# Attention and ternary layer on one core: out-projections moved to odd steps, and the last pair's normalising, rounding and biases rearranged

## The chip, the cores and the metric

One Trainium2 chip, one of its cores. The metric is the device time of one execution in microseconds, the median of several runs. TensorE, VectorE, ScalarE, POOL (GpSimd) and SyncE (here only a queue of DMAs) each run their own instruction stream and meet at semaphores.

## The reference, cut to what matters

```python
# x: (1, 2048, 128); 16 heads of 64; Wq, Wk, Wv: (128, 1024); Wo: (1024, 128)
n = layernorm(x)
q, k, v = heads(n @ Wq), heads(n @ Wk), heads(n @ Wv)
attn = softmax(causal(q @ k.T / 8))            # per head, 2048 x 2048
x = x + merge(attn @ v) @ Wo + bo
n = layernorm(x)
x_int = clip(round(n / scale), -127, 127)
out = x + (x_int * scale) @ (ternary_weight - 1).T + bias
```

All of it is float32.

## The kernel before, in words

The 16 heads are worked in eight pairs (A and B, 64 rows each). A pair is cut into four blocks of 512 queries; block b has 4(b+1) tiles of 128 keys, so a pair has 40 units (b, j). All loops are unrolled into steps. `all_steps` (L503) gives every engine the same list, 40 steps per pair from step 8 on, so that the steps 40 to 47 of one pair are units 0 to 7 of the next.

On TensorE (L849) a step u does three things. It computes the scores of unit u, four fp32r matmuls into one of two double banks of PSUM (L758). It computes two items: products of q and k rows, in the other order, 40 items ahead, from which VectorE takes row maxima (L742, L1068). In even steps it also computes the values of units u-2 and u-1, f32 products of 64 columns per head that run side by side (L777). In odd steps the items come first, then the scores; in even steps the scores, the items, the values. At the end of a step stands at most one event.

ScalarE takes the exponential of each unit's scores (L918) into a ring of five buffers. POOL masks the diagonal tiles (L1349) and adds the probabilities up for the row sums (L1360); for blocks 2 and 3 VectorE adds head B's half (L1091). Exp of a unit waits until the unit five before it is added up.

The events come from a table written by hand, `EVENTS` (L95) for pairs 1 to 7 and `FIRST_EVENTS` (L86) for pair 0: step number, kind, which pair it belongs to (0 this one, 1 the next, -1 the one before), block. All use one bank of PSUM, `misc`, so each waits until the one before has been drained (L490).

- k and q: the next pair's projections, three fp32r matmuls (L646 to L648). ScalarE copies the high part to `stage` (L880), VectorE the low part (L994), and SP's queue places both with six or four DMAs (L537).
- v: six fp32r matmuls of 256 columns (L659 to L661), for two pairs at once, so only every other pair has them. ScalarE copies them out.
- shift: a turn of the row maxima (L689); ScalarE negates it and SP puts it into the extra row of q (L559).
- sum: the row sums by a matmul with ones (L693). VectorE turns, inverts and spreads them and divides, into `o_norm` (L1048 to L1066), in the next step.
- out: the out-projection, an f32 product of 512 columns (L716); VectorE adds it to `yT` (L1010). In the last pair it is eight f32 matmuls of `yT` (L702) and eight of `o_norm` (L709), and VectorE adds to x (L1157).

VectorE takes the drain of a step's event at the beginning of the next step, before that step's items (L1257). SP asks for the weights of the pair after next at the k event of block 0 (L614), and POOL splits them into high and low parts in step 31 (L1418), after all q events of the pair before them.

The last pair also carries the second layer, block by block. `LAST_WORK` (L111) is VectorE's: measure (mean and variance of the rows), invert (the reciprocal root), round (times 1/scale, plus a large constant), limit and join or both as clip (L1188 to L1205), and the bias (L1207). `LAST_ROOTS` (L110) and `LAST_HELP` (L117) are ScalarE's: the square root, which needs another table than exp, so that each stands between two table loads, and the normalising of a block (L910). `LAST_EVENTS` (L104) are TensorE's: qturn, four f32 turns of the rounded block (L728), and prod, the product with the ternary weights (L735); heads is the out-projection of the last block, head by head (L673), with the sums from L804. SP stores each finished block (L611).

```python
item, item, scores                 # odd step, then its event
scores, item, item, values, values # even step, then its event
```

## Time and profile before

| | us |
|---|---|
| median of 3 runs | 874.36 |
| lowest and highest | 873.0, 876.28 |
| the profiled execution | 872.55 |
| its span, first to last instruction | 870.7 |
| TensorE busy in the span | 840.3 (97%) |
| VectorE, POOL, ScalarE busy | 710.4, 499.9, 385.5 |
| mean granted clock of TensorE | 0.984 of full speed |

TensorE is busy without a break from some 60 us on; the pairs last about 101 us each. The chain of work that ended last is 86% TensorE's. The end of a matmul is modelled and lies after the start of the next, so costs are read from start to start. Step 8 of the last pair begins at about 765 us. A releaser in brackets is the instruction that ended an engine's idle time.

### The profile page before, as it was taken

How to read it: one execution, taken by the hardware profiler on the slowest of the kernel's cores; microseconds unless marked ns; L12 is line 12 of the kernel's file. 1: busy time of each engine (PE TensorE's matmuls, PEld its weight loads, DVE VectorE, ACT ScalarE, POOL GpSimd, SP SyncE). 2: the span in 40 equal slices, each digit the busy share in tenths (PEclk: the TensorE clock that was granted, in tenths of full speed). 3: DMA queues.
4: the chain of work that ended last, by engine and by line, in shares of the span. 5: the costliest groups of instructions: out<-in, count | busy, mean ns of one | idle time of the engine just before them, and what ended most of it. 6: DMA issues, size and time to landing. Idle time of an engine off the chain costs nothing.

```text
span 870.7 us, 13076 instructions
## 1 busy us (share of the span) xinstructions
PE 840.3 (97%) x3945; PEld 504.6 (58%) x3945; DVE 710.4 (82%) x1703; ACT 385.5 (44%) x564; POOL 499.9 (57%) x474
## 2 busy tenths in 40 slices
PE   4899999999999999999999999999999999999995
PEld 3555555556556565556565665556655665555454
DVE  7877998787976989778887889778887799767887
ACT  4544444344444443444443444444434444344662
POOL 5756547744566457564466546674465655673561
PEclk9999999999999999999999999999999999999995
DMA  3214350333205341243303342053112434020001
GB/s 88 49 26 110 76 146 14 72 87 83 47 14 119 73 115 38 62 94 74 74 13 72 86 104 83 14 126 89 42 33 49 101 73 122 13 74 2 0 13 37
DMA packets 40278, 56.69 MB, mean 65 GB/s; under 512 B 6928, under 2 KB 17168, under 8 KB 39696
## 3 DMA queue, kind: packets, MB, share of 16 engines
q1 hardware_dynamic: 40208, 55.86, 26.5%
q8 instruction: 31, 0.51, 0.3%
q14 instruction: 39, 0.32, 0.1%
HBM read 4.33 MB, written 1.05 MB: 6 GB/s over the span
## 4 chain that ended last, share of the span: by engine, by line
PE 86%; DVE 8%; issue 3%; POOL 2%; ACT 0%; DMA 0%; ACTq 0%; DVEq 0%; POOLq 0%
PE o_ps L791 27%; PE max L754 16%; PE st L770 13%; PE st L773 13%; PE misc L716 3%; PE misc L693 3%; PE misc L646 2%; PE misc L648 2%; PE misc L647 2%; POOL acc L1382 1%; PE misc L659 1%; DVE acc L1106 1%; PE misc L661 1%; PE misc L660 1%; DVE part_max L1075 1%
## 5 line engine op out<-in xcount | busy, mean ns | idle before, releaser
L1382 POOL TENSOR_TENSOR acc<-acc,probs 128x512 f32<-128x512 f32 (+5 forms) x256 | 342.5, 1338 | 196.3 <-ACT probs L926 181.1
L926 ACT ACTIVATE probs<-st 128x1024 f32<-128x1024 f32 (+1 forms) x320 | 280.8, 895 | 366.5 <-PE st L773 361.9
L1075 DVE TENSOR_REDUCE part_max<-max 128x1 f32<-128x512 f32 x384 | 253.6, 681 | 41.9 <-PE max L754 41.0
L791 PE MATMUL o_ps<-probs,v 128*64 128x512 f32 (+3 forms) x1280 | 271.2, 543 | 2.8 <-POOL probs L1357 2.7
L1106 DVE TENSOR_TENSOR acc<-acc,probs 128x512 f32<-128x512 f32 (+1 forms) x192 | 164.7, 858 | 2.1 <-POOL probs L1357 1.1
L791 PEld LDWEIGHTS o_ps<-probs,v 128*64 128x64 f32 x1280 | 76.7, 136 | 127.3 <-issue 84.6
L1378 POOL TENSOR_TENSOR acc<-probs 128x512 f32<-128x512 f32 (+2 forms) x32 | 54.1, 1691 | 92.7 <-ACT probs L926 92.7
L1080 DVE TENSOR_REDUCE part_max<-max 128x1 f32<-128x256 f32 (+1 forms) x188 | 76.4, 406 | 14.8 <-PE max L754 13.5
L1357 POOL TENSOR_SCALAR_AFFINE_SELECT probs<-probs 128x256 f32<-128x256 f32 x128 | 60.6, 474 | 47.3 <-ACT probs L926 46.2
L994 DVE TENSOR_TENSOR stage<-misc,stage 128x512 fp32r<-128x512 f32 x56 | 38.7, 691 | 43.9 <-ACT stage L880 43.1
L1081 DVE CUSTOM_DVE_ANT_0 junk<-max,mask_qk 128x128 f32<-128x128 f32 x252 | 70.5, 280 | 4.7 <-PE max L754 4.7
L770 PE MATMUL st<-qx_1a,kx_1a 128*128 128x512 f32 (+2 forms) x160 | 60.6, 379 | 0.0
L770 PE MATMUL st<-qx_0a,kx_0a 128*128 128x512 f32 (+2 forms) x160 | 59.4, 371 | 0.0
L770 PE MATMUL st<-qx_1b,kx_1b 128*128 128x512 f32 (+2 forms) x160 | 58.5, 366 | 0.0
L770 PE MATMUL st<-qx_0b,kx_0b 128*128 128x512 f32 (+2 forms) x160 | 58.1, 363 | 0.0
L754 PE MATMUL max<-kx_0b,qx_0b 128*128 128x512 f32 (+2 forms) x158 | 53.8, 417 | 0.7 <-DVE part_max L1075 0.2
L754 PE MATMUL max<-kx_1b,qx_1b 128*128 128x512 f32 (+2 forms) x160 | 53.4, 414 | 0.9 <-DVE part_max L1075 0.8
L754 PE MATMUL max<-kx_0a,qx_0a 128*128 128x512 f32 (+2 forms) x158 | 52.2, 405 | 1.1 <-DVE part_max L1075 0.3
L754 PE MATMUL max<-kx_1a,qx_1a 128*128 128x512 f32 (+2 forms) x160 | 51.4, 401 | 0.0
L1050 DVE STREAM_TRANSPOSE recip<-misc 128x512 f32<-128x512 f32 x31 | 22.2, 716 | 25.6 <-PE misc L694 25.6
L754 PEld LDWEIGHTS max<-kx_1b,qx_1b 128*128 128x128 f32 x160 | 28.0, 188 | 25.8 <-issue 11.0
L754 PEld LDWEIGHTS max<-kx_0b,qx_0b 128*128 128x128 f32 x158 | 28.1, 188 | 24.9 <-issue 12.5
(203 smaller groups left out, 1268.4 us busy)
## 6 DMA issues: line engine op xcount, KB each, us to landing
kx_1a<-stage SPq DMA_DIRECT2D x32, 128.0 KB, 2.3
kx_1b<-stage SPq DMA_DIRECT2D x32, 128.0 KB, 2.3
qx_1a<-stage SPq DMA_DIRECT2D x32, 128.0 KB, 2.2
qx_1b<-stage SPq DMA_DIRECT2D x32, 128.0 KB, 2.3
v<-xn SPq DMA_DIRECT2D x4, 1024.0 KB, 4.6
kx_0a<-stage SPq DMA_DIRECT2D x24, 128.0 KB, 2.3
kx_0b<-stage SPq DMA_DIRECT2D x24, 128.0 KB, 2.3
qx_0a<-stage SPq DMA_DIRECT2D x24, 128.0 KB, 2.3
```

The lines of the kernel that those rows point to most:

```text
L754: pe.matmul(to[:, 0:w], qx[pair.parity][h][:, BLOCK * b + P * r:BLOCK * b + P * (r + 1)], kx[pair.parity][h][:, BLOCK * ch:BLOCK * ch + w] ...
L770: pe.matmul(to[:, c0:BLOCK], kx[pair.parity][h][:, keys], qx[pair.parity][h][:, BLOCK * b + c0:BLOCK * (b + 1)], start=True, stop=False, s ...
L773: mm = pe.matmul(to[:, c0:BLOCK], ky[pair.parity][h][:, keys], qy[b % 2][h][:, c0:BLOCK], start=False, stop=True, skip_group_check=True)
L791: mm = pe.matmul(o_ps[HEAD * h:HEAD * (h + 1), c0:BLOCK], v_sb[pair.parity][:, j, HEAD * h:HEAD * (h + 1)], probs[u % RING][:, h, c0:BLOCK ...
L926: act.activation(probs[u % RING][:, :, c0:BLOCK], st_ps[u % 2][:, :, c0:BLOCK], ACT.Exp, scale=SCALE).then_inc(probs_done, 1)
L1075: dve.tensor_reduce(part_max[:, b, row, ch:ch + 1], logits[:, :], AX.X, ALU.max).then_inc(max_taken, 1)
L1080: dve.tensor_reduce(part_max[:, b, row, b:b + 1], logits[:, 0:P * r], AX.X, ALU.max)
L1081: dve.tensor_tensor_reduce(out=junk[row % 2][:, :], in0=logits[:, P * r:P * (r + 1)], in1=mask_qk[:, :], scale=1.0, scalar=LOWEST, op0=ALU ...
L1106: dve.tensor_tensor(to[:, c0:BLOCK], to[:, c0:BLOCK], probs[u % RING][:, B, c0:BLOCK], ALU.add).then_inc(acc_shared, 1)
L1357: pool.affine_select(out=tile, in_=tile, compare_op=ALU.is_ge, fill=0.0, base=0, pattern=[[0, 2], [1, P]], channel_multiplier=-1).then_inc ...
L1378: pool.tensor_tensor(to[:, :, c0:BLOCK], probs[(u - 1) % RING][:, heads, c0:BLOCK], probs[u % RING][:, heads, c0:BLOCK], ALU.add).then_inc ...
L1382: pool.tensor_tensor(to[:, :, c0:BLOCK], to[:, :, c0:BLOCK], probs[u % RING][:, heads, c0:BLOCK], ALU.add).then_inc(acc_pool, 1)
```

## The change

The tables of events change: out-projections go from steps 4, 12, 18, 30 to 5, 9, 17, 31; k from 5, 9, 17, 25 to 1, 13, 23, 29; q from 11, 13, 19, 29 to 11, 19, 25, 33; v from 1, 10, 16, 20, 22, 24, 28, 33 to 10, 12, 16, 18, 20, 22, 28, 34; one shift from 31 to 30. Sums stay. The last pair has a table of its own, with the same places and its block 2 out in step 30. SP asks for Wo at the q event of block 0 (step 11) and for the other weights still at the k event of block 0, now step 1.

In the last pair the root of block 0 is taken together with that of block 1, its measuring, inverting, normalising, rounding and clipping come 5 to 10 steps later, and its qturn and prod in steps 31 and 32. Block 2's limiting leaves step 38 and is done with the join in step 41. The heads of B are scaled on ScalarE and then added. The last block is rounded and clipped in two halves, the second half's first two operations on POOL, and POOL adds the biases of blocks 2 and 3 at the end. The diff, cut to its core (the rest declares semaphores, the helpers that address the rows, and a column of zeros):

```diff
 EVENTS = {
-    1: ("v", 0, 6), 2: ("sum", -1, 3), 4: ("out", -1, 3), 5: ("k", 1, 0), 6: ("sum", 0, 0), 8: ("shift", 0, 2),
-    9: ("k", 1, 1), 10: ("v", 0, 7), 11: ("q", 1, 0), 12: ("out", 0, 0), 13: ("q", 1, 1), 14: ("sum", 0, 1),
-    16: ("v", 1, 0), 17: ("k", 1, 2), 18: ("out", 0, 1), 19: ("q", 1, 2), 20: ("v", 1, 1), 21: ("shift", 0, 3),
-    22: ("v", 1, 2), 24: ("v", 1, 3), 25: ("k", 1, 3), 26: ("sum", 0, 2), 28: ("v", 1, 4),
-    29: ("q", 1, 3), 30: ("out", 0, 2), 31: ("shift", 1, 0), 32: ("shift", 1, 1), 33: ("v", 1, 5),
+    1: ("k", 1, 0), 2: ("sum", -1, 3), 5: ("out", -1, 3), 6: ("sum", 0, 0), 8: ("shift", 0, 2), 9: ("out", 0, 0),
+    10: ("v", 0, 6), 11: ("q", 1, 0), 12: ("v", 0, 7), 13: ("k", 1, 1), 14: ("sum", 0, 1), 16: ("v", 1, 0),
+    17: ("out", 0, 1), 18: ("v", 1, 1), 19: ("q", 1, 1), 20: ("v", 1, 2), 21: ("shift", 0, 3), 22: ("v", 1, 3),
+    23: ("k", 1, 2), 25: ("q", 1, 2), 26: ("sum", 0, 2), 28: ("v", 1, 4), 29: ("k", 1, 3), 30: ("shift", 1, 0),
+    31: ("out", 0, 2), 32: ("shift", 1, 1), 33: ("q", 1, 3), 34: ("v", 1, 5),
 }
 
 
+FINAL_EVENTS = {
+    2: ("sum", -1, 3), 5: ("out", -1, 3), 6: ("sum", 0, 0), 8: ("shift", 0, 2), 9: ("out", 0, 0), 10: ("v", 0, 6),
+    12: ("v", 0, 7), 14: ("sum", 0, 1), 17: ("out", 0, 1), 21: ("shift", 0, 3), 26: ("sum", 0, 2), 30: ("out", 0, 2),
+}
+
+
 LAST_EVENTS = {
-    27: ("qturn", 0, 0), 28: ("prod", 0, 0), 34: ("xturn", 0, 3), 35: ("qturn", 0, 1), 36: ("prod", 0, 1),
+    31: ("qturn", 0, 0), 32: ("prod", 0, 0), 34: ("xturn", 0, 3), 35: ("qturn", 0, 1), 36: ("prod", 0, 1),
     41: ("heads", 0, 3), 42: ("qturn", 0, 2), 48: ("prod", 0, 2), 49: ("qturn", 0, 3),
     50: ("prod", 0, 3),
 }
 
-LAST_ROOTS = {18: (0,), 26: (1,), 34: (2,), 45: (3,)}
+LAST_ROOTS = {26: (0, 1), 34: (2,), 45: (3,)}
 LAST_WORK = {
-    16: ("measure", 0), 19: ("invert", 0), 21: ("measure", 1), 22: ("round", 0), 24: ("clip", 0), 27: ("invert", 1),
-    29: ("round", 1), 31: ("measure", 2), 32: ("clip", 1), 35: ("invert", 2), 38: ("round and limit", 2), 41: ("join", 2),
-    43: ("measure", 3), 44: ("bias", 2), 46: ("invert", 3), 47: ("round", 3), 48: ("clip", 3),
-    50: ("bias", 3),
+    21: ("measure", 0), 22: ("measure", 1), 27: ("invert", 0), 29: ("round", 0), 30: ("clip", 0), 31: ("round", 1),
+    32: ("clip", 1), 33: ("measure", 2), 35: ("invert", 2), 38: ("round", 2), 41: ("clip", 2),
+    43: ("measure", 3), 46: ("invert", 3), 47: ("round", 3), 48: ("clip", 3),
 }
 LAST_HELP = {
-    20: ("normalise", 0), 28: ("normalise", 1), 37: ("normalise", 2), 41: ("root set", 3), 46: ("normalise", 3),
+    28: ("normalise", 0), 30: ("normalise", 1), 37: ("normalise", 2), 41: ("root set", 3), 46: ("normalise", 3),
 }
...
-    table = FIRST_EVENTS if now.is_first else EVENTS
+    table = FIRST_EVENTS if now.is_first else FINAL_EVENTS if now.is_last else EVENTS
...
+        def rounded(eng, ts):
+
+            return eng.tensor_scalar(block_rows(ts), block_rows(ts), per_scale[:, :], ROUND, ALU.mult, ALU.add)
+
+        def unscaled(eng, ts):
+
+            at = P * (ts[0] % PER_BLOCK)
+            return eng.tensor_scalar(unclipped[:, at:at + P * len(ts)], block_rows(ts), ROUND, scale_used[:, :],
+                                     ALU.subtract, ALU.mult)
+
+        def add_block_bias(eng, b):
+
+            x2 = x_sb[:, PER_BLOCK * b:PER_BLOCK * (b + 1), :]
+            bias = fbias_sb[:, :].rearrange("p (o d) -> p o d", o=1).to_broadcast((P, PER_BLOCK, DIM))
+            return eng.tensor_tensor(x2, x2, bias, ALU.add)
...
-                        if kind == "k" and arg == 0:
+                        if kind == "q" and arg == 0:
 
 
                             load_wo(of)
-                            if (of + 1).exists:
-                                load_qkv(of + 1)
+                        elif arg == 0 and (of + 1).exists:
+                            load_qkv(of + 1)
...
-                    pe.wait_ge(quant_done, arg + 1)
-                    for to, at in last_banks(kind, arg):
+                    for n, (to, at) in enumerate(last_banks(kind, arg)):
+                        pe.wait_ge(quant_done, arg + n + 1)
...
+                elif kind == "heads":
+                    act.wait_ge(filled["out"], BLOCKS * PAIRS - 1)
+                    act.wait_ge(rec_done, BLOCKS * PAIRS)
+                    for n, (bank_of, h, rs) in enumerate(head_banks()):
+                        if h == A:
+                            continue
+                        act.wait_ge(filled["heads"], n + 1)
+                        for r in rs:
+                            ins = act.activation(o_norm[:, P * r:P * (r + 1)], bank_of[:, P * r:P * (r + 1)], ACT.Identity,
+                                                 bias=zero[:, :], scale=rec[:, PER_BLOCK * h + r:PER_BLOCK * h + r + 1])
+                    ins.then_inc(heads_b, 1)
...
-                    link(dve.reciprocal(rec[:, 0:2 * PER_BLOCK], st_ps[0][:, 0, 0:2 * PER_BLOCK]))
+                    dve.reciprocal(rec[:, 0:2 * PER_BLOCK], st_ps[0][:, 0, 0:2 * PER_BLOCK]).then_inc(rec_done, 1)
+                    dve.wait_ge(rec_done, BLOCKS * PAIRS)
                     dve.wait_ge(drained["xturn"], 1)
                     for n, (bank_of, h, rs) in enumerate(head_banks()):
+                        if h == B:
+                            continue
                         dve.wait_ge(filled["heads"], n + 1)
                         for r in rs:
                             x_t = x_sb[:, PER_BLOCK * arg + r, :]
                             ins = dve.scalar_tensor_tensor(out=x_t, in0=bank_of[:, P * r:P * (r + 1)],
                                                            scalar=rec[:, PER_BLOCK * h + r:PER_BLOCK * h + r + 1],
                                                            in1=x_t, op0=ALU.mult, op1=ALU.add)
-                        if n < 3:
-                            link(ins)
-                    ins.then_inc(drained["out"], 1)
+                    link(ins)
+                    ts = slice(PER_BLOCK * arg, PER_BLOCK * (arg + 1))
+                    dve.wait_ge(heads_b, 1)
+                    dve.tensor_tensor(x_sb[:, ts, :], x_sb[:, ts, :], o_norm.rearrange("p (t d) -> p t d", d=DIM),
+                                      ALU.add).then_inc(drained["out"], 1)
...
+                    if arg >= BLOCKS - 2:
+                        dve.wait_ge(biased, arg - 1)
...
                 own = [t for t in ts if t not in helped_tiles(b)]
-
-                def added(ts):
-                    x = xn[:, ts[0]:ts[-1] + 1, :].rearrange("p t d -> p (t d)")
-                    return dve.tensor_scalar(x, x, per_scale[:, :], ROUND, ALU.mult, ALU.add)
-
                 if own:
                     link(normalise(dve, own))
-                    added(own)
-                dve.wait_ge(xn_helped, b + 1)
-                added(helped_tiles(b)).then_inc(round_done, 1)
+                    rounded(dve, own).then_inc(round_done, 1)
+                else:
+                    dve.wait_ge(xn_helped, b + 1)
+                    rounded(dve, ts).then_inc(round_done, 1)
                 dve.wait_ge(round_done, b + 1)
 
-            def limit(b):
-                ts = block_tiles(b)
-                xq = xn[:, ts.start:ts.stop, :].rearrange("p t d -> p (t d)")
-                link(dve.tensor_scalar(unclipped[:, :], xq, ROUND, scale_used[:, :], ALU.subtract, ALU.mult))
-                link(dve.tensor_scalar(above[:, :], unclipped[:, :], 0.0, top[:, :], ALU.max, ALU.min))
-
-            def join(b):
+            def clip(b):
+                halves = (0, 2) if b == BLOCKS - 1 else (0,)
                 if b >= 2:
                     dve.wait_ge(filled["qturn"], b - 1)
                 else:
                     dve.wait_ge(w_done, PAIRS)
-                ins = dve.scalar_tensor_tensor(out=quant[b % 2][:, :], in0=unclipped[:, :], scalar=0.0, in1=above[:, :],
-                                               op0=ALU.min, op1=ALU.add)
-                if b < BLOCKS - 1:
-                    link(ins)
-                    ins = dve.tensor_scalar(quant[b % 2][:, :], quant[b % 2][:, :], bottom[:, :], None, ALU.max)
-                ins.then_inc(quant_done, 1)
-                dve.wait_ge(quant_done, b + 1)
+                for n, r in enumerate(halves):
+                    ts = range(PER_BLOCK * b + r, PER_BLOCK * (b + 1) - (2 if len(halves) > 1 and not n else 0))
+                    at = slice(P * r, P * r + P * len(ts))
+                    if n:
+                        dve.wait_ge(half_unclipped, 1)
+                    else:
+                        link(unscaled(dve, ts))
+                    link(dve.tensor_scalar(above[:, at], unclipped[:, at], 0.0, top[:, :], ALU.max, ALU.min))
+                    ins = dve.scalar_tensor_tensor(out=quant[b % 2][:, at], in0=unclipped[:, at], scalar=0.0,
+                                                   in1=above[:, at], op0=ALU.min, op1=ALU.add)
+                    if b < BLOCKS - 1:
+                        link(ins)
+                        ins = dve.tensor_scalar(quant[b % 2][:, :], quant[b % 2][:, :], bottom[:, :], None, ALU.max)
+                    ins.then_inc(quant_done, 1)
+                    dve.wait_ge(quant_done, b + n + 1)
 
...
+            pool.wait_ge(small_in, 16 * 4)
+            pool.wait_ge(limits_ready, 1)
+            pool.wait_ge(xn_helped, BLOCKS - 1)
+            pool.wait_ge(filled["heads"], len(head_banks()))
+            add_block_bias(pool, BLOCKS - 2).then_inc(biased, 1)
+            pool.wait_ge(xn_helped, BLOCKS)
+            link(rounded(pool, helped_tiles(BLOCKS - 1)))
+            unscaled(pool, helped_tiles(BLOCKS - 1)).then_inc(half_unclipped, 1)
+            pool.wait_ge(half_unclipped, 1)
+            pool.wait_ge(round_done, BLOCKS)
+            add_block_bias(pool, BLOCKS - 1).then_inc(biased, 1)
```

## Rows read from the trace of the kernel before

**Rows 1.** the stretch 360 to 460 us: length, then busy us of each engine
```profile
360.00:460.00 100.00, 100.00 (x482) 60.96 (x481) 79.70 (x188) 44.56 (x68) 56.68 (x53) 1.00 0.28 66
```

**Rows 2.** what TensorE waited for: us in total, times, longest
```profile
PE misc L716 <- DVE o_norm L1066: 2.6, 7, 0.4
```

**Rows 3.** order of time, TensorE, an out in an even step: start, us, instruction
```profile
395.70 1.94 PE L791 MATMUL o_ps<-probs,v 128*64 128x512 f32 x8
397.56 1.12 PE L716 MATMUL misc<-o_norm,wo 128*128 128x512 f32 x2
398.99 0.39 PE L770 MATMUL st<-qx_1a,kx_1a 128*128 128x512 f32 x1
```

**Rows 4.** order of time, TensorE, an f32 turn between scores
```profile
821.86 0.39 PE L773 MATMUL st<-qy_1b,ky_1b 128*128 128x512 f32 x1
822.09 0.60 PE L728 MATMUL max<-ident,v 128*128 128x128 f32 x4
822.44 0.48 PE L770 MATMUL st<-qx_1a,kx_1a 128*128 128x512 f32 x1
```

**Rows 5.** DMA issues: count, KB each, median us to landing
```profile
kx_1a<-stage SPq DMA_DIRECT2D x32, 128.0 KB, 2.3
```

**Rows 6.** order of time, POOL, unit 35 of pair 3
```profile
443.71 1.27 POOL L1382 TENSOR_TENSOR acc<-acc,probs 128x512 f32<-128x512 f32 x1 [2.54 <-ACT probs L926]
```

**Rows 7.** order of time, TensorE, last pair, items of step 18
```profile
798.03 1.04 PE L754 MATMUL max<-kx_1b,qx_1b 128*128 128x512 f32 x2 [0.81 <-DVE part_max L1075]
```

**Rows 8.** order of time, ScalarE, last pair: root and normalise of block 0
```profile
798.31 1.28 ACT L907 ACT_TABLE_LOAD   x1
799.92 1.28 ACT L926 ACT_TABLE_LOAD   x1
808.67 1.65 ACT L914 ACTIVATE xn<-x_sb,drift,inv 128x128 f32<-128x128 f32 x4 [2.38 <-DVE drift L1169]
```

**Rows 9.** TensorE in order of time, then two stretches (the fraction near the end is the granted clock)
```profile
811.54 1.42 PE L791 MATMUL o_ps<-probs,v 128*64 128x384 f32 x4 [1.96 <-POOL probs L1357]
...
811.50:815.20 3.70, 3.66 (x12) 2.21 (x12) 2.85 (x4) 0.52 (x2) 3.15 (x5) 0.54 0.00 1
852.60:870.00 17.40, 10.26 (x48) 8.72 (x48) 12.63 (x40) 2.22 (x6) 0.00 (x0) 0.50 0.11 31
```

**Rows 10.** order of time, TensorE, then ScalarE, last pair, steps 28 to 30
```profile
825.42 1.16 PE L735 MATMUL max<-twT,v 128*128 128x128 f32 x8
828.35 1.94 PE L791 MATMUL o_ps<-probs,v 128*64 128x512 f32 x8
...
827.79 1.91 ACT L926 ACTIVATE probs<-st 128x1024 f32<-128x1024 f32 x2
```

**Rows 11.** order of time, VectorE, last pair: clips of blocks 0 and 1
```profile
815.26 0.69 DVE L1191 TENSOR_SCALAR v<-xn,columns 128x512 f32<-128x512 f32 x1
...
817.75 0.69 DVE L1211 TENSOR_TENSOR x_sb<-x_sb,fbias_sb 128x512 f32<-128x512 f32 x1
...
832.31 0.69 DVE L1157 TENSOR_TENSOR x_sb<-misc,x_sb 128x512 f32<-128x512 f32 x1 [1.61 <-PE misc L709]
...
836.09 1.51 DVE L1191 TENSOR_SCALAR v<-xn,columns 128x512 f32<-128x512 f32 x1
...
840.30 1.66 DVE L1211 TENSOR_TENSOR x_sb<-x_sb,fbias_sb 128x512 f32<-128x512 f32 x1
841.99 1.49 DVE L1106 TENSOR_TENSOR acc<-acc,probs 128x512 f32<-128x512 f32 x2
```

**Rows 12.** order of time, ScalarE, exps of steps 33 and 34
```profile
837.15 1.94 ACT L926 ACTIVATE probs<-st 128x1024 f32<-128x1024 f32 x2 [1.97 <-PE st L773]
```

**Rows 13.** order of time, TensorE, values of units 34 and 35 and last sums
```profile
842.70 1.94 PE L791 MATMUL o_ps<-probs,v 128*64 128x512 f32 x8
...
852.69 1.87 PE L804 MATMUL st<-ones,acc 128*128 128x1 f32 x8 [0.78 <-DVE acc L1106]
```

**Rows 14.** line L396 of the whole run: ns min/median/max, first and last start
```profile
L396 POOL TENSOR_SCALAR xn<-x_sb,mean_var,inv x8: 792/796/806, 16.0 to 21.6; 128x128 f32<-128x128 f32 x8
```

More of the change, by code:

```diff
@@ L272, in build @@
         fix = sb("fix", [P, TILES])
-        columns = sb("columns", [P, 8])
+        columns = sb("columns", [P, 9])
         drift = sb("drift", [P, TILES])
-        eps, bo_sb, scale_sb, scale_used, per_scale, warm, top, bottom = (columns[:, n:n + 1] for n in range(8))
+        eps, bo_sb, scale_sb, scale_used, per_scale, warm, top, bottom, zero = (columns[:, n:n + 1] for n in range(9))
         fbias_sb = sb("fbias_sb", [P, DIM])
@@ L312, in build @@
         round_done = sem("round_done")
+        half_unclipped = sem("half_unclipped")
+        heads_b = sem("heads_b")
+        biased = sem("biased")
+        limits_ready = sem("limits_ready")
         filled = {k: sem(f"filled_{k}") for k in PER_PAIR}
@@ L362, in acc_ready, with block_rows @@
             wait(eng, acc_pool, pair.count(ACC_POOL_PAIR, ACC_POOL0[b] + ACC_POOL[b]))
+        def block_rows(ts):
+            return xn[:, ts[0]:ts[-1] + 1, :].rearrange("p t d -> p (t d)")
+        def rounded(eng, ts):
[8 more added lines that the diff above has]
+            return eng.tensor_tensor(x2, x2, bias, ALU.add)
         def head_banks():
@@ L1198, in join @@
                     dve.wait_ge(w_done, PAIRS)
-                ins = dve.scalar_tensor_tensor(out=quant[b % 2][:, :], in0=unclipped[:, :], scalar=0.0, in1=above[:, :],
-                                               op0=ALU.min, op1=ALU.add)
-                if b < BLOCKS - 1:
-                    link(ins)
-                    ins = dve.tensor_scalar(quant[b % 2][:, :], quant[b % 2][:, :], bottom[:, :], None, ALU.max)
-                ins.then_inc(quant_done, 1)
-                dve.wait_ge(quant_done, b + 1)
+                for n, r in enumerate(halves):
[13 more added lines that the diff above has]
+                    dve.wait_ge(quant_done, b + n + 1)
             def add_bias(b):
-                ts = block_tiles(b)
-                x2 = x_sb[:, ts.start:ts.stop, :]
-                bias = fbias_sb[:, :].rearrange("p (o d) -> p o d", o=1).to_broadcast((P, PER_BLOCK, DIM))
-                link(dve.tensor_tensor(x2, x2, bias, ALU.add))
+                link(add_block_bias(dve, b))
             dve.memset(eps[:, :], EPS / 4)
@@ L1215, in _ @@
             link(dve.memset(part_max[:, :, :, :], LOWEST))
+            dve.memset(zero[:, :], 0.0)
             dve.memset(warm[:, :], 0.0).then_inc(dconsts, 1)
@@ L1253, in _ @@
             link(dve.tensor_scalar(top[:, :], scale_used[:, :], QB, 1e4, ALU.mult, ALU.min))
-            link(dve.tensor_scalar(bottom[:, :], top[:, :], -1.0, None, ALU.mult))
+            dve.tensor_scalar(bottom[:, :], top[:, :], -1.0, None, ALU.mult).then_inc(limits_ready, 1)
+            dve.wait_ge(limits_ready, 1)
             dve.wait_ge(consts, 5)
@@ L1288, in step @@
                     elif work == "clip":
-                        limit(b)
-                        join(b)
+                        clip(b)
                         if b < BLOCKS - 2:
                             add_bias(b)
-                    elif work == "round and limit":
-                        round_off(b)
-                        limit(b)
-                    elif work == "join":
-                        join(b)
-                    elif work == "bias":
-                        add_bias(b)
             all_steps(step)
```

## The prediction

> **What bounds the kernel now.** I read four views in order: the stretches, TensorE's waits, the order of time inside two steps, and the last pair.
>
> The stretches first. In a middle pair TensorE is busy for all of its 100 us, while VectorE has some 80 and ScalarE 45 [rows 1]. So between the ends only TensorE's own stream counts: a moved event is worth what it costs inside that stream, plus any wait it makes or removes. TensorE's waits list one that comes seven times, once per pair boundary: the out-projection L716 waits 0.37 us for `o_norm` [rows 2]. It is the out-projection in step 4, two short steps after its sum.
>
> The last pair is another matter. VectorE's reciprocal-root work and ScalarE's table loads stand in the queues that also serve the scores, and TensorE waits for them.
>
> **The change, part by part.**
>
> *Events, pairs 1 to 7.* k and q were in odd steps already and stay in odd ones, so TensorE's share is the same. What changes place in kind: four out-projections per pair go from even to odd steps, two v events and one shift from odd to even. In an even step the out stands between the values and the items; values (397.56 less 395.70 = 1.86), out and two items take 3.29 us [rows 3]. Less the values, two items at the 0.23 that a 512-column fp32r matmul takes from start to start (821.86 to 822.09) [rows 4] and 0.1 for changing over, an out costs 0.86. In an odd step it stands between two groups of scores. The nearest row is the f32 turn L728 in the last pair, which has just that place. It starts 0.23 after the score before it, the normal spacing, and the first score after it lasts 0.48 where its neighbour has 0.39 [rows 4]. So entering costs nothing and leaving 0.09. 28 outs by 0.09 is +2.5 us. Ends: -0.1 each (VectorE's drain of the out no longer stands ahead of the two reductions that TensorE's next items wait for), -2.8, and +0.2 each, were entering to cost the same again, +5.6. I take +2.5, by the nearest row.
>
> The wait goes: the sum stays in step 2, the out moves to 5, and one more step's scores and items lie between: 7 x 0.37 = -2.6 us [rows 2].
>
> What hides the rest. The queue of SP issues the placements of k and q, four or six DMAs each, which land in 2.3 us [rows 5]; the tightest is now q of block 1, placed from step 19 and used by items in step 24, over 10 us. Weights for the next pair are asked for in step 1, those of Wo in step 11, both a dozen steps ahead. If that cover were gone, an item would wait up to 2.3 us per pair. On POOL, the split of step 31 now waits for the q of step 33 instead of 29: up to two steps with the sums of units 32 to 34 queued behind. POOL catches up in an idle stretch, 2.54 us of it ahead of unit 35 alone [rows 6]; exp of unit 37 is the first to wait for such a sum, so I cost it at nothing; without the cover it is about one sum, 1.3 us a pair. Moving v and shift costs nothing. Sum of this part: -0.1.
>
> *Last pair, early.* The measuring of block 0 in step 16 sits ahead of VectorE's reductions, and TensorE's next item stood 0.81 us for one of them [rows 7]. In step 21 there are no items left. I take -1.0, as the second item of that pair was late too. Then ScalarE: root 0 takes two table loads, 798.31 to 801.20, and normalise 0 holds it from 808.67, after 2.38 us of waiting for VectorE [rows 8]. Exp queues behind, the mask on POOL behind exp, and TensorE waits 1.96 us for it; then the granted clock is at half for about 3.4 us, 0.54 in the mean [rows 9], which costs another 1.7. All of that leaves this place: root 0 joins root 1 in step 26, normalise 0 goes to 28. -3.7. Together -4.7; bounds -3 (the clock falls anyway) and -5.7.
>
> The Trainium skill (ScalarE: Activation LUTs, What ACT_TABLE_LOAD costs) has each switch of table at about 2.66 us with its drain. These rows show 2.89 for two loads and a root, so less than that; by the page the merged root would be worth some 5.3 us of ScalarE instead of 2.9. It changes no term, as ScalarE's time there is paid in waits that I have taken from TensorE.
>
> *Last pair, middle.* Here the work lands again, and now with less room. (a) The qturn and prod of block 0 leave steps 27 and 28, so TensorE reaches the values of unit 29 earlier, by some 1.4 us (a turn is 0.35, 822.09 to 822.44 [rows 4], a prod 1.16 with its modelled end) than the 828.35 + 0.93 of before, while exp 29 still starts when the normalising ends, 827.79, and takes 0.96 [rows 10]. TensorE waits about +0.9. (b) Clip 0 (step 30) is due one step later on TensorE (qturn, step 31), where it had three steps. A clip took 2.5 us (815.26 to 817.75) and 4.2 us (836.09 to 840.30) [rows 11]; the out of step 30 (1.9 us) covers most: +0.5, between 0 and 1.5. (c) Measure 2 (step 33) now stands behind both clips, both biases and both roundings, and ScalarE takes root 2 in step 34. Before, ScalarE was through exp of step 34 at 839.1, and VectorE came to the sum of step 32 only at 841.99 [rows 11, 12]. VectorE now has in addition clip 0, 2.5 to 4.2, its bias, 0.7 to 1.7, and a round, about 0.5; less 1.61 of idle that it had at 832.31 [rows 11]. So it finishes measure 2 at about 845, and ScalarE, at 839.1 plus 1.4 of (a) and (b), stands for some 4.5 us, then for 2.9 of loads: exp 35 ends near 849. TensorE wants it at 842.70 + 0.9 + 1.4 = 845.0 [rows 13]. +3.5, less than the 4 of that sum since VectorE's slow cases thin out when TensorE and POOL stand; ends 0 (VectorE at its quick durations throughout) and +6. (d) Half of a second fall of the clock of 1.7: +0.9. Together +5.8.
>
> *The end.* Before, round and limit of block 2 kept VectorE from the last sums, and TensorE waited 0.78 for them [rows 13]; now only the round is ahead: -0.7. Heads split between VectorE and ScalarE, block 3 in halves: earlier turns of the first half. Against it POOL does two tiles' rounding: its normalising took 0.80 a tile [rows 14], so two passes of two tiles are up to 3.2 us, where VectorE's own way was under 1.5; the biases of POOL come beside VectorE's clip. I take +0.2 for all of this, ends -1.5 and +1.5.
>
> The Trainium skill speaks against this part: SBUF — State Buffer, Who interferes with whom, says that VectorE and GpSimd share one pair of ports under an exclusive lock. The rows agree as far as they go: the same clip has 2.5 us where POOL is idle and 4.2 beside its sums [rows 11].
>
> Sum: -0.1 - 4.7 + 5.8 - 0.5 = +0.5. The profiled execution took 872.55 us (span 870.7 and 1.85 around it), so 873.0 in its terms; the median of the three runs is 1.8 above it, 874.36, and in its terms that is **874.9 us**, no difference. A measurement of this kernel can tell about 0.5% (4.4 us) from no change.
>
> **Rivals.**
>
> 1. *VectorE keeps up.* Before, it worked the middle of the last pair with idle stretches, and its clip can be 2.5 us. Then (b), (c) and (d) are nothing, (a) stays: -0.1 - 4.7 + 0.9 - 0.5 = -4.4; with outs at their lower end -9.7. Centre 868.5. For it: quick durations; against: VectorE was 3 us behind ScalarE at 842 with less to do [rows 11, 12]. Chance 0.25.
>
> 2. *Slower: the clock doesn't come back.* Before, the granted clock was at 1.2 GHz for one short stretch at 811.5 and again for the whole end [rows 9]. The mechanism's place is the wait at the values of unit 35: TensorE idles there for 3.5 us, the clock falls, and the thin steps that follow keep it low up to the last sums at 852.69, which in the kernel before ran at full clock: the values at 842.70 last 1.94 like those at 395.70 [rows 3, 13]. Some 7 us of TensorE work at half speed instead of the 0.9 of (d): +6, so 881. It decides if the wait in (c) exceeds the 1.96 us that brought the fall before. Chance 0.12.
>
> 3. *Outs cost 0.2 in odd steps.* Then 28 x 0.11 more, +3.1: 878.0. For it: the nearest row is a turn and no product of 512 columns. Chance 0.13.
>
> 4. *The early stall isn't cured*, so that the change does not do that part: the diagonal masks still come late without normalise 0. +3.7: 878.6. Little speaks for it, as other pairs pass there without a wait. It shares its chance with my forecast's upper side, 0.05.
>
> **How the numbers follow.** My forecast has 0.45. Faster by over 0.5% (below 870.0) is most of rival 1 and a tip of the forecast: 0.24. Slower (above 878.7): rival 2 and parts of 3 and 4: 0.17. The rest, 0.59, lies between. The range goes from rival 1's centre to just short of rival 2: 868.0 to 879.5.
>
> **What the changed profile would show.** Right: no wait of L716 for `o_norm`; the first score after an odd out longer by 0.09; middle pairs within 1 us of before; no TensorE wait and no half clock around 811; root 2 on ScalarE idle for measure 2 some microseconds, and TensorE waiting for probs at the values of unit 35. Wrong: VectorE at measure 2 before ScalarE is through exp 34; middle pairs that differ by over 2 us; half clock from 845 to the end.

## The result, and the profile after

The changed kernel takes 882.92 us (median of 4 runs, 882.41 to 883.2), the kernel before 873.68 (4 runs, 872.35 to 876.28): a ratio of 1.0101, 95% interval 1.0076 to 1.0127. It is slower by 1.0%, clear of the interval, and outside the range of the prediction. The profiled execution took 883.11 us, with a span of 881.4 against 870.7.

**Where the time went.** From the values of one even step to those of the next, start to start, the two traces can be laid side by side; "step 30" below is the stretch from the values of step 30 to those of step 32, so it holds the event of step 31 too. The values of step 8 of the last pair start at 772.8 us before and at 782.4 after: 9.6 us are lost by then, and only some 1.1 us behind it. Of the 9.6, boundaries between pairs hold most. The stretch that answers to [rows 1]:

```profile
360.00:460.00 100.00, 99.03 (x472) 60.17 (x470) 79.02 (x189) 45.93 (x68) 54.11 (x53) 1.00 0.27 63
```

TensorE was busy for all of it before and now has gaps. What it waited for most from 60 us to the last pair (us in total, times, longest):

```profile
PE max L783 <- DVE part_max L1122: 7.0, 11, 0.9
```

The wait for `o_norm` [rows 2] is gone as forecast. In its place is one that the kernel before hardly had (0.3 us in that stretch): the items L783 wait 7.0 us for VectorE's reductions. One of the seven boundaries in order of time, VectorE, then TensorE:

```profile
564.27 0.72 DVE L1097 STREAM_TRANSPOSE recip<-misc 128x512 f32<-128x512 f32 x1 [0.94 <-PE misc L723]
564.91 0.66 DVE L1122 TENSOR_REDUCE part_max<-max 128x1 f32<-128x512 f32 x1
565.48 0.23 DVE L1101 RECIPROCAL rec<-recip 128x16 f32<-128x16 f32 x1
565.64 0.49 DVE L1127 TENSOR_REDUCE part_max<-max 128x1 f32<-128x384 f32 x1
...
566.47 0.72 DVE L1105 STREAM_TRANSPOSE misc<-rec 128x512 f32<-128x512 f32 x1
...
567.22 0.69 DVE L1113 TENSOR_TENSOR o_norm<-o_raw,misc 128x512 f32<-128x512 f32 x1
567.83 1.97 DVE L1122 TENSOR_REDUCE part_max<-max 128x1 f32<-128x512 f32 x3
```

```profile
566.82 0.87 PE L820 MATMUL o_ps<-probs,v 128*64 128x256 f32 x8
...
568.57 0.98 PE L783 MATMUL max<-kx_1a,qx_1a 128*128 128x512 f32 x2 [0.87 <-DVE part_max L1122]
...
570.31 1.02 PE L745 MATMUL misc<-o_norm,wo 128*128 128x512 f32 x2
```

The sum of step 2 gives VectorE two turns, a reciprocal and a division (2.4 us), which stand among and ahead of the reductions of the items. An item needs the bank that a reduction empties. The first reduction behind the division starts at 567.83 and lets the items of step 5 go at 568.57. Before, the out-projection stood in just that gap. The same boundary in the kernel before, VectorE, then TensorE and the weight load of the item behind the out:

```profile
561.08 1.28 DVE L1075 TENSOR_REDUCE part_max<-max 128x1 f32<-128x512 f32 x2
...
561.30 1.10 PE L716 MATMUL misc<-o_norm,wo 128*128 128x512 f32 x2 [0.37 <-DVE o_norm L1066]
561.81 0.19 PEld L754 LDWEIGHTS max<-kx_1a,qx_1a 128*128 128x128 f32 x1 [0.24 <-DVE part_max L1075]
561.84 0.96 PE L754 MATMUL max<-kx_1a,qx_1a 128*128 128x512 f32 x2
```

The out waited 0.37 us for the division and ran. The item behind it shows no wait of its own, but its weight load does, for the reduction of 561.08: without the out the item would have started at 561.8 as well. The out filled a hole that was there anyway. Now the hole is empty, 0.87 us, and the out is paid in step 5.

**Even pairs lose more than odd ones**: start to start, 103.2 us became 103.6 in odd pairs and 99.0 became 101.5 in even ones (those with two v events instead of six). Of the 2.1 us between the two losses 1.4 is bookkeeping: the v event of block 6 moved from step 1 to step 10 of an even pair, and so out of the stretch of the odd pair before it, 0.7 from the one to the other. Two places make up the rest and a little more. Step 30 of pair 4, VectorE, then TensorE, and the same VectorE instruction in pair 3:

```profile
532.00 1.77 DVE L1153 TENSOR_TENSOR acc<-acc,probs 128x512 f32<-128x512 f32 x1
...
535.02 1.04 PE L783 MATMUL max<-kx_1b,qx_1b 128*128 128x512 f32 x2 [0.17 <-DVE part_max L1122]
...
430.07 0.68 DVE L1153 TENSOR_TENSOR acc<-acc,probs 128x512 f32<-128x512 f32 x1
```

From step 30 to 32 it is 6.47 us instead of 5.80 in the three even pairs, and 5.70 instead of 5.81 in odd ones. The long sum is not new. The kernel before has it at the same place, with the out behind the values and no wait of the items behind the out; VectorE, then TensorE:

```profile
527.65 1.78 DVE L1106 TENSOR_TENSOR acc<-acc,probs 128x512 f32<-128x512 f32 x1
...
530.24 1.13 PE L716 MATMUL misc<-o_norm,wo 128*128 128x512 f32 x2
530.80 1.03 PE L754 MATMUL max<-kx_1b,qx_1b 128*128 128x512 f32 x2
```

So this is a second hole of the same kind. It hid an out; what stands there now is the shift, which starts at 534.58, 0.44 us ahead of the items, and they wait for a reduction all the same, while the out is paid in step 31. Step 38 has 0.36 more in pairs 2 and 4: POOL's sum stands ahead of its mask, and TensorE's weight loads for the values wait for the mask. POOL, then the weight loads:

```profile
552.51 1.28 POOL L1419 TENSOR_TENSOR acc<-acc,probs 128x512 f32<-128x512 f32 x1
...
553.75 0.86 POOL L1394 TENSOR_SCALAR_AFFINE_SELECT probs<-probs 128x256 f32<-128x256 f32 x1
...
554.66 0.20 PEld L820 LDWEIGHTS o_ps<-probs,v 128*64 128x64 f32 x4 [0.99 <-POOL probs L1394]
```

**The last pair.** TensorE has no wait from 803 to 815 us and the granted clock is 1.00 there, where it had been 0.54 [rows 9]. That time comes back later. TensorE; then ScalarE; then VectorE:

```profile
834.55 1.08 PE L820 MATMUL o_ps<-probs,v 128*64 128x512 f32 x4 [0.79 <-ACT probs L966]
...
839.73 0.63 PE L757 MATMUL max<-ident,v 128*128 128x128 f32 x4 [1.19 <-DVE v L1249]
...
853.74 1.08 PE L820 MATMUL o_ps<-probs,v 128*64 128x512 f32 x4 [1.91 <-ACT probs L966]
```

```profile
847.16 1.28 ACT L947 ACT_TABLE_LOAD   x1
851.05 0.30 ACT L947 ACTIVATE root<-mean_var,columns 128x4 f32<-128x4 f32 x1 [2.61 <-DVE mean_var L1176]
851.37 1.28 ACT L966 ACT_TABLE_LOAD   x1
852.66 1.02 ACT L966 ACTIVATE probs<-st 128x1024 f32<-128x1024 f32 x1
```

```profile
846.43 1.69 DVE L391 TENSOR_TENSOR x_sb<-x_sb,fbias_sb 128x512 f32<-128x512 f32 x1
...
849.75 0.86 DVE L1171 BATCH_NORM_STATS2 stats<-x_sb 128x6 f32<-128x128 f32 x4
850.64 0.38 DVE L1176 BATCH_NORM_AGGREGATE mean_var<-stats 128x2 f32<-128x6 f32 x4
```

The chain is the one drawn in the prediction: VectorE comes to measure 2 late, root 2 waits for it, exp 35 behind the root, TensorE behind exp. The end, TensorE, POOL and VectorE:

```profile
861.31 2.25 PE L833 MATMUL st<-ones,acc 128*128 128x1 f32 x16
...
873.02 0.66 PE L757 MATMUL max<-ident,w_raw 128*128 128x128 f32 x2 [3.44 <-DVE w_raw L1245]
875.28 0.69 PE L757 MATMUL st<-ident,w_raw 128*128 128x128 f32 x2 [1.60 <-DVE w_raw L1245]
```

```profile
871.40 0.62 POOL L379 TENSOR_SCALAR xn<-xn,columns 128x256 f32<-128x256 f32 x1 [4.23 <-ACT xn L954]
872.12 1.15 POOL L384 TENSOR_SCALAR v<-xn,columns 128x256 f32<-128x256 f32 x1
873.35 1.26 POOL L391 TENSOR_TENSOR x_sb<-x_sb,fbias_sb 128x512 f32<-128x512 f32 x1
```

```profile
873.38 1.39 DVE L1244 TENSOR_SCALAR v<-v,columns 128x256 f32<-128x256 f32 x1 [0.50 <-POOL v L384]
874.80 0.42 DVE L1245 SCALAR_TENSOR_TENSOR w_raw<-v 128x256 f32<-128x256 f32 x1
```

The last sums run without the wait of [rows 13]. But the second half's turn waits 1.60 us, and VectorE's limit of that half, 0.46 for the first half, takes 1.39, from just behind the start of POOL's bias to its end. The Trainium skill (SBUF — State Buffer, Who interferes with whom) has that in VectorE's modes with both ports, which a tensor_scalar can enter, the one of the two engines that issues first holds the shared ports for its whole instruction and the other is blocked. The rows agree to within some 0.2 us: 873.35 + 1.26 = 874.61, and VectorE's instruction, 0.35 where POOL is idle, ends at 874.77.

### The profile page after: what moved, and what is told of

Same layout as the page of the kernel before. It is cut to its first block, busy times and chain, and to the rows that moved or that the text cites. A ratio compares the mean times of both kernels' runs of the same rounds, so it can differ in the third digit from the quotient of the medians.

```text
span 881.4 us, 13075 instructions
## 1 busy us (share of the span) xinstructions
PE 843.1 (96%) x3945; PEld 503.8 (57%) x3945; DVE 704.4 (80%) x1695; ACT 388.6 (44%) x565; POOL 504.5 (57%) x478
## 4 chain that ended last, share of the span: by engine, by line
PE 78%; DVE 10%; issue 5%; POOL 4%; ACT 1%; DMA 1%; SPq 0%; DVEq 0%; ACTq 0%; POOLq 0%
PE o_ps L820 24%; PE max L783 15%; PE st L799 12%; PE st L802 12%; POOL acc L1419 3%; PE misc L722 3%; PE misc L745 3%; DVE part_max L1122 2%; PE misc L675 2%; PE misc L677 1%; PE misc L676 1%; PE misc L688 1%; DVE recip L1097 1%; DVE misc L1105 1%; PE misc L689 1%
## 5 line engine op out<-in xcount | busy, mean ns | idle before, releaser
L799 PE MATMUL st<-qx_1a,kx_1a 128*128 128x512 f32 (+2 forms) x160 | 65.3, 408 | 0.1
L799 PE MATMUL st<-qx_0a,kx_0a 128*128 128x512 f32 (+2 forms) x160 | 63.8, 399 | 0.2 <-DMA qy_1b<-shift 0.2
L783 PE MATMUL max<-kx_1a,qx_1a 128*128 128x512 f32 (+2 forms) x160 | 51.3, 396 | 4.4 <-DVE part_max L1122 4.0
L783 PE MATMUL max<-kx_0a,qx_0a 128*128 128x512 f32 (+2 forms) x158 | 51.9, 400 | 3.7 <-DVE part_max L1122 3.1
L783 PE MATMUL max<-kx_1b,qx_1b 128*128 128x512 f32 (+2 forms) x160 | 51.9, 399 | 0.7 <-DVE part_max L1122 0.5
L783 PE MATMUL max<-kx_0b,qx_0b 128*128 128x512 f32 (+2 forms) x158 | 50.5, 397 | 0.7 <-DVE part_max L1122 0.2
L783 PEld LDWEIGHTS max<-kx_1a,qx_1a 128*128 128x128 f32 x160 | 27.3, 188 | 30.5 <-DVE part_max L1122 13.4
L783 PEld LDWEIGHTS max<-kx_1b,qx_1b 128*128 128x128 f32 x160 | 27.8, 188 | 24.8 <-DVE part_max L1122 13.6
```

What stands on the lines that cost most here:

```text
L783: pe.matmul(to[:, 0:w], qx[pair.parity][h][:, BLOCK * b + P * r:BLOCK * b + P * (r + 1)], kx[pair.parity][h][:, BLOCK * ch:BLOCK * ch + w] ...
L799: pe.matmul(to[:, c0:BLOCK], kx[pair.parity][h][:, keys], qx[pair.parity][h][:, BLOCK * b + c0:BLOCK * (b + 1)], start=True, stop=False, s ...
```

## The experiments

Times are medians, with the kernel before run on the same chip (873.3 to 873.6). The ratio is to that; "less than the changed kernel" is against its 882.92.

**1 and 2. One half of the change each.** `mid_only` is the kernel before with the new `EVENTS` and the new order of weight loads for pairs 1 to 6, and the old table as `FINAL_EVENTS` for the last pair. `end_only` is the changed kernel with the old table in both names. Both need the line that chooses:

```diff
-    table = FIRST_EVENTS if now.is_first else EVENTS
+    table = FIRST_EVENTS if now.is_first else FINAL_EVENTS if now.is_last else EVENTS
```

> The kernel before with the new table of events in pairs 1 to 6 only; the last pair keeps its old table and its old end. Theory 1 (VectorE is behind after the sum of step 2, and the out in step 4 ran in time that TensorE would have waited anyway; the same, smaller, in step 30 of the even pairs): the loss is in the middle, 8 to 9 us slower than before. Theory 2 (the last pair's rearranged work loses it): within 1 us of before. Theory 3 (an out between scores costs more than one behind values): also some 8 us slower, but spread evenly over the steps 9, 17, 31 and 5 of each pair, 0.3 us each.

> The changed kernel with the old table of events everywhere, so only the last pair's roots, roundings, clips, heads and biases are as in the change. Theory 1: the middle is as before and the last pair is what the trace showed, about 1 us longer than before: 874 to 876. Theory 2: about 883, as the change. My prediction had this part at about +0.6.

Measured: mid_only 880.83 us, ratio 1.0076 (1.0054 to 1.0098); end_only 874.11, ratio 1.0000 (0.9988 to 1.0012). So the loss is the middle table's. mid_only has the waits of the changed kernel (items for VectorE's reductions 7.3 us, 13 times, in the whole run) and of those for `o_norm` only the one of the last boundary (0.4 us), where it has the old table. The last pair costs nothing net, with the same gains and losses at the same steps as in the changed kernel.

**3. The out of the boundary back in step 4**, all else as changed; the diff is cut, and `FINAL_EVENTS` has the same edit.

```diff
-    1: ("k", 1, 0), 2: ("sum", -1, 3), 5: ("out", -1, 3),
+    1: ("k", 1, 0), 2: ("sum", -1, 3), 4: ("out", -1, 3),
```

> The changed kernel with one of the four outs back where it was, from step 5 to step 4, in pairs 1 to 7. Theory 1: it runs in VectorE's backlog there and costs nothing, so 7 x 0.9 = 6 us faster than the change, about 877, and the idle of the items of step 5 (0.87 and 0.35) is gone. Theory 3: 7 x 0.3 = 2 us faster at most.

Measured: 877.23 us, ratio 1.0039 (1.0027 to 1.0051), 5.7 less than the changed kernel. From step 44 to 46 it is 4.93 to 4.97 us instead of 5.83 at each of the seven boundaries, 0.88 less. Its out and the items behind it:

```profile
565.33 1.10 PE L745 MATMUL misc<-o_norm,wo 128*128 128x512 f32 x2 [0.37 <-DVE o_norm L1113]
565.86 0.96 PE L783 MATMUL max<-kx_1a,qx_1a 128*128 128x512 f32 x2
```

The wait of 0.37 us is back, and the time is shorter for it. This is the main cause, shown by undoing it alone.

**4. Something else in the hole**: k of block 0 in step 4, the out still in step 5.

```diff
-    1: ("k", 1, 0), 2: ("sum", -1, 3), 5: ("out", -1, 3),
+    2: ("sum", -1, 3), 4: ("k", 1, 0), 5: ("out", -1, 3),
```

> The changed kernel with the k of block 0 in step 4 instead of step 1, the out still in step 5. Theory 1: whatever TensorE does at the end of step 4 is hidden by VectorE's backlog, so the 0.7 of the three matmuls goes in six pairs: 4 us faster than the change, about 879. If the out itself were what cost (theory 3), nothing is won: 883.

Measured: 880.41 us, ratio 1.0074 (1.0047 to 1.0101). Step 40, which it leaves, is 0.68 shorter; step 44, which it enters, 0.12 longer, and a k event is 0.70 long. So the hole takes a k nearly for nothing, though k has to wait for `misc` there. The six boundaries give 3.4 us by this, the medians of 4 runs 2.5. TensorE's waits up to the last pair:

```profile
PE max L783 <- DVE part_max L1122: 1.7, 5, 0.9
PE misc L675 <- DVE o_norm L1113: 1.6, 6, 0.3
```

**5. Step 30 as well**: experiment 3, and the out of block 2 back from 31 to 30, the shift to 31 (`EVENTS` only).

```diff
-    30: ("shift", 1, 0), 31: ("out", 0, 2),
+    30: ("out", 0, 2), 31: ("shift", 1, 0),
```

> As out4_back, and the out of block 2 back from step 31 to 30 with the shift at 31, in pairs 1 to 7. Theory 1 (the end of an even step hides work wherever VectorE is late with the step's reductions): the 0.8 that step 30 lost in pairs 2, 4 and 6 is back, less 0.1 in the odd ones: about 2 us below out4_back, 875.2. If the loss in step 30 had another cause (POOL's split that waits for q, or the q of step 33), it stays: 877.2.

Measured: 876.48 us, ratio 1.0031 (1.0018 to 1.0044). The medians differ by only 0.75 from experiment 3, less than their spread; the trace is plainer: 0.63 to 0.67 less at step 30 in even pairs, 0.11 more in odd ones, 1.6 in all.

**6. VectorE's backlog itself.** The changed kernel, in which three reductions a pair, of the items of steps 3 and 4, read 128 of their 512 columns. It leaves out part of the row maxima.

```diff
-                    dve.tensor_reduce(part_max[:, b, row, ch:ch + 1], logits[:, :], AX.X, ALU.max
+                    width = P if k in (46, 48, 49) else BLOCK
+                    dve.tensor_reduce(part_max[:, b, row, ch:ch + 1], logits[:, 0:width], AX.X, ALU.max
```

> The changed kernel, but VectorE reduces only 128 of 512 columns in three items per pair, two of step 4 and one of step 3, some 0.4 us less each (part of the row maxima is left out; the shift of the softmax is then another). The event table is the change's. Theory 1: TensorE's items in step 5 wait for VectorE's backlog and nothing else, so the 0.87 and 0.35 of idle shrink by up to 1.2 per pair: 5 to 8 us faster than the change, 875 to 878. If the wait came from the event itself or from o_norm, nothing changes: 883.

Measured: 876.65 us, ratio 1.0026 (1.0012 to 1.0039), 6.3 less than the changed kernel. TensorE has the same instructions in the same order. Step 44 falls by 1.0 us, from 5.83 to 4.8, and step 42 by 0.15, at each of the seven boundaries. VectorE's queue at the boundary is the cause, not the place of the out as such. The same view as above, up to the last pair:

```profile
PE max L783 <- DVE part_max L1123: 2.2, 10, 0.3
```

**7. Measure 2 ahead of clip 1**, in end_only, with the turns of blocks 3 and 0 in steps 32 and 33 and the product in 34.

```diff
-    31: ("qturn", 0, 0), 32: ("prod", 0, 0), 34: ("xturn", 0, 3),
+    32: ("xturn", 0, 3), 33: ("qturn", 0, 0), 34: ("prod", 0, 0),
...
-    32: ("clip", 1), 33: ("measure", 2),
+    32: ("measure", 2), 33: ("clip", 1),
```

> From end_only (old events, new end): measure 2 before clip 1 (steps 32 and 33 instead of 33 and 32), and the turn of block 3's yT at 32, qturn 0 at 33, prod 0 at 34 instead of 34, 31, 32. Theory: the wait of ScalarE's root for the measuring goes, and with it TensorE's 1.91 at the values of unit 35; the 1.19 at qturn 0 goes too: 3 us below end_only, 871. Rival: clip 1 becomes late for qturn 1 in step 35 and takes one of them back: 873.

Measured: 871.39 us, ratio 0.9972 (0.9962 to 0.9982), 2.7 less than end_only. Root 2 does not wait any more. Step 30 is 1.84 shorter (0.35 of it is the turn that left) and step 36 2.11. Step 34 gives 2.16 back: 1.48 is a new wait, of the turn of block 1 for clip 1, and most of the rest is the product that moved in:

```profile
836.93 0.30 ACT L950 ACTIVATE root<-mean_var,columns 128x4 f32<-128x4 f32 x1
...
839.87 0.63 PE L760 MATMUL max<-ident,w_raw 128*128 128x128 f32 x4 [1.48 <-DVE w_raw L1252]
```

**8. The last block's second half on VectorE**, in end_only; POOL keeps its biases, the last one behind the clips.

```diff
-                        dve.wait_ge(half_unclipped, 1)
+                        dve.wait_ge(xn_helped, BLOCKS)
+                        link(rounded(dve, ts))
+                        link(unscaled(dve, ts))
...
-            pool.wait_ge(xn_helped, BLOCKS)
-            link(rounded(pool, helped_tiles(BLOCKS - 1)))
-            unscaled(pool, helped_tiles(BLOCKS - 1)).then_inc(half_unclipped, 1)
-            pool.wait_ge(half_unclipped, 1)
-            pool.wait_ge(round_done, BLOCKS)
+            pool.wait_ge(quant_done, BLOCKS + 1)
```

> From end_only: the second half of the last block is rounded on VectorE like the first, POOL only adds the biases and the last one after the clip. Theory (POOL's two passes and its bias hold the port and the second half): VectorE's 1.39 for a clip of 256 columns is 0.46 again, and the second turn doesn't wait 1.60: 1.5 us below end_only, 872.6. Rival: VectorE needs as long for the four halves as it waited: no difference.

Measured: 873.04 us, ratio 0.9993 (0.9982 to 1.0004), 1.1 less than end_only in the medians and 1.7 in the spans (870.6 against 872.3). The wait for the second half is 0.87:

```profile
863.79 0.35 DVE L1249 TENSOR_SCALAR v<-v,columns 128x256 f32<-128x256 f32 x1
...
864.66 0.69 PE L760 MATMUL st<-ident,w_raw 128*128 128x128 f32 x2 [0.87 <-DVE w_raw L1250]
```

**9 and 10. Both repairs, and then the turn of block 1 two steps later.** The diff is what better_end_turn_1_later has over better_end.

```diff
-    35: ("qturn", 0, 1), 36: ("prod", 0, 1),
+    37: ("qturn", 0, 1), 38: ("prod", 0, 1),
```

> Tables of the kernel before for pairs 1 to 7, the new end with both repairs together: measure 2 ahead of clip 1 with the turns of blocks 3, 0 moved to steps 32 to 34, and the last block's second half rounded on VectorE. Theory: the two places do not touch each other (one is at 835 to 855 us, the other after the last sums), so the gains add: measure 2 earlier gave 2.7 us against the new end alone, the half on VectorE 1.1 in the median and 1.7 in the span. Expected 870.0 us, ratio to before 0.996, and the wait of the turn for the joined second half under 1.0 us. Rival: the last block's rounding on VectorE now comes when VectorE is still behind with the work of block 2 (clip 2, split), since the clip 1 that moved back pushed it: then the half gains nothing and the time is that of the first repair alone, 871.4.

> As better_end, and the turn of q of block 1 and its product moved from steps 35 and 36 to 37 and 38. With measure 2 ahead of clip 1, TensorE stood 1.5 us at this turn for the clip. Theory: two steps later the clip is there, the wait of 1.5 us goes and nothing waits for the product: 1.5 us less than better_end, 868.5. Rival: ScalarE takes exp 39 and the product's eviction and split late, or the time is only handed on to the next wait, that for the last sums or for clip 2 (as half of what the earlier repair freed was): then within 0.5 us of better_end.

Measured: better_end 870.4 us (5 runs, 868.94 to 871.06), ratio 0.9958 (0.9944 to 0.9971): the two gains add, and it is 0.4% faster than the kernel before. better_end_turn_1_later 872.99 (12 runs, 870.73 to 874.98), ratio 0.9996 (0.9982 to 1.0009). Its theory failed and the rival's mechanism came: the wait of 1.5 us goes, but step 38 is 3.77 longer. The profiled executions, 870.80 and 870.84, are as near as the rival said; the median is 2.6 higher. ScalarE, which has to copy the turn out, was in the normalising of block 2, for which VectorE had come late:

```profile
845.28 1.65 ACT L957 ACTIVATE xn<-x_sb,drift,inv 128x128 f32<-128x128 f32 x4 [2.45 <-DVE drift L1219]
846.84 0.56 ACT L945 COPY v<-max 128x512 f32<-128x512 f32 x1
...
847.54 1.45 PE L767 MATMUL max<-twT,v 128*128 128x128 f32 x8 [2.47 <-ACT v L945]
```

Behind this wait the granted clock falls, and part of the 3.77 us is work at the half level; the stretch that follows:

```profile
847.50:851.00 3.50, 3.46 (x18) 2.54 (x20) 1.46 (x4) 0.77 (x2) 1.08 (x3) 0.60 0.07 20
```

The twelve runs spread over 4 us. The six from 873.6 us up have a mean granted clock of 0.981 or 0.982, the other six 0.985 to 0.990. So the longer time goes with a lower clock; which stretch of them has it, no trace shows, as only one of the shorter ones was profiled.

## Why the prediction was wrong

- **The step that failed** is "The wait goes: ... 7 x 0.37 = -2.6 us", and with it the sum of the middle pairs, -0.1 against +9.6 measured. The wait did go. What failed is to take its length as the worth of the move. Behind the waiting out stood items that were late for the same VectorE queue, so the out cost nothing beyond its wait where it stood, and moving it cost its full length in step 5. Per boundary the forecast was -0.37 + 0.09 = -0.28; experiment 3 has +0.88, over seven boundaries +8.1 from forecast to measurement. The prediction even said that TensorE's next items wait for reductions, and used it to bound the price of an out from below. I had read TensorE's own waits and not those of its weight loads: these waited for `part_max` 33.5 us in all, 74 times, in the kernel before, so the items were only just covered. Its own sign of being wrong, middle pairs over 2 us apart from before, came in the even pairs (2.5).
- **Outs at +0.09.** An out in an odd step costs 0.86 to 0.91 (steps 8 and 16: +0.16 and +0.21 over a projection of 0.70 that it replaces). In even steps leaving one out gave back 0.62 (step 12 of pair 3) and 0.82 to 0.86 (step 18). So the size was about right, and rival 3, outs at 0.2 over their price everywhere, is not what happened. The sign that was named for it, a next score longer by 0.09, did not show: the out of 570.31 takes 0.46 from start to start and the score behind it 0.40 more than the usual 0.23, 0.86 together. The count of 28 is one too many, since the last pair's block 2 stays in step 30.
- **The same step failed in step 30**: 3 x 0.67 - 3 x 0.11 = +1.7, where six outs at +0.09 made +0.5. VectorE's sum was long there before the change too (1.78), the out ran while the reductions behind it caught up, and the shift in its place is too short to be worth the same. Experiment 5 swaps the two back and gives 1.6. **"Moving v and shift costs nothing"** missed step 38 of two even pairs, 2 x 0.36 = +0.7; that this comes from the new timing was only read from the trace. Together with the boundaries (7 x 0.88 = 6.2) this is 8.6 of the 9.6; the rest is spread over the steps of the other outs.
- **Last pair, early**, forecast -4.7: measured -3.9 up to the values of step 30 (9.56 to 4.34 us behind, less the 1.35 of the qturn and prod that left). Step 22 alone gave 2.95, with the half clock gone, and the wait of [rows 7] went. In end_only, where the outs stay, that one shows by itself as -1.17. Right in mechanism; the bounds were -3 and -5.7. Rival 4 is out.
- **Last pair, middle**, forecast +5.8, measured +4.5 up to the values of step 38 (4.34 to 10.17 us behind, less the 1.35 that came in): (a) 0.93 for 0.9; (b) 1.35 for 0.5, within its 0 to 1.5, and it was clip 0 on VectorE as said; (c) 2.1 for 3.5. The measuring was done when the sum had it, but the sum put both table loads behind it, and the first (847.16) ran ahead of the wait; and TensorE came later by the 0.85 that (b) was too small. (d) nothing for 0.9, as the clock stayed at 1.00 from 815 to 861 us. This was luck of the one execution. Behind the same wait, 1.90 to 1.92 us, the clock stayed up in the traces of after, end_only, out4_back and out4_out30_back and fell in those of k_at_4, short_reduces and half_on_vector, where step 36 takes 7.83 to 7.85 us instead of 6.25 and step 38 gives 0.15 to 0.5 of it back. So a fall costs 1.1 to 1.5, and half of 1.7 was a fair price. TensorE of half_on_vector, then one of its stretches:

```profile
844.23 1.08 PE L823 MATMUL o_ps<-probs,v 128*64 128x512 f32 x4 [1.91 <-ACT probs L969]
...
845.74:847.24 1.50, 1.50 (x9) 1.50 (x8) 0.14 (x1) 0.00 (x0) 1.42 (x3) 0.50 0.00 0
```

- **Rival 2**, a clock that stays down up to the last sums, came in none: in these three it is back at 1.00 within step 38. Its condition, a wait of over 1.96 us at this place, was never met. Experiment 7 shows (c), and that a new wait takes back 1.48 of the 3.1 us of waits (1.19 and 1.91) that it cures.
- **The end**, forecast -0.5, measured +0.5: the last sums gave 1.3 for the 0.7, and the halves with POOL cost 1.7 instead of 0.2. For "two passes of two tiles" the rows show 0.62 + 1.15, well inside the 3.2 us that were allowed, but I left VectorE's own instruction beside the bias at its short duration.
- **Net.** Without the middle pairs the forecast held: end_only is 874.11 us, ratio 1.0000, where the terms of the last pair gave +0.6. Part of that is luck, since the early part, (b) and the end came out dearer by 0.8, 0.9 and 1.0, and (c) and (d) cheaper by 1.4 and 0.9. Rival 1 was no nearer, VectorE did not keep up. None of the rivals was "the hole that the out fills", and the one slower case was put into the last pair. The range was drawn from the bounds of the terms I had, and the middle pairs had bounds of -5.4 and +3 only.

## What to carry to other kernels

A short wait ahead of an instruction may be the visible end of a longer one: before a move is worth the wait it removes, look whether the instruction behind it was ready too, in the queue of the engine that both wait for. The instruction that waits may stand there for nothing. And where one engine's queue sets the pace at a point, put the filler in the hole: an event of 0.70 us cost 0.12 there. Where one profiled execution is at full clock behind a wait, look at those of its neighbours before calling it settled. Two instructions that share ports are worth placing apart; work given to a second engine is free only if its neighbour's instructions stay short.

## What the runs showed of the hardware

- VectorE's sum of 512 columns takes 0.68 us alone (430.07) and 1.77 or 1.78 beside a sum of POOL's (532.00, 527.65). Its limit of 256 columns, 0.35 alone, took 1.39 beside POOL's bias.
- POOL needs 0.62 and 1.15 us for the two operations on 128x256 that take VectorE 0.35 each. VectorE was at work beside both, so how much of the second is POOL's own is not shown.
- Two table loads and the root between them are 1.28 + 0.30 + 1.28, and the next exponential starts 0.01 us behind (852.66). The 2.61 us that ScalarE stood between the loads for VectorE's measuring are as much as both loads.
- TensorE's wait of 1.91 us at unit 35 was followed by full clock in four traces and by half clock for some 3 us in three, with the same work around it.
